# Two-layer attention and expert kernel: first batch of layer two moved into layer one's last pass, routing and expert blocks one group on

## The chip, the cores and the metric

The kernel runs on one core of a Trainium2 chip. The metric is the device time of one execution in microseconds (us); each version is timed in several runs and the median is compared. One execution is also taken with the hardware profiler, and all rows in this document come from such executions. TensorE is called PE, VectorE DVE, ScalarE ACT, GpSimd POOL, and SyncE, whose queue issues plain DMAs, SP.

## The reference

The input x has 4 batches of 512 tokens with 128 features. Two layers follow, each adding an attention and a feed-forward part of the same normalised input:

```python
xn = _layernorm(x, axis=-1)
x = x + _L0_attn_ref(xn, ...) + _L0_ffn_ref(xn, ...)
xn = _layernorm(x, axis=-1)
x = x + _L1_attn_ref(xn, ...) + _L1_ffn_ref(xn, ...)
return x
```

Layer one's attention is linear: sigmoids of Q and K (16 heads of 64), a state KV per head, Q times KV over Q times the sum of K, an output projection, then a residual and a norm with gamma and beta. Its feed-forward part has a shared expert (silu of a gate times an up product, then down) and one of eight experts per token, chosen by the largest logit and fed with the token times a sigmoid score. Layer two's attention is causal softmax attention with 16 query heads of 8 and 4 key heads; queries and keys are scaled to unit length and rotated by position. Its feed-forward part sends each token to the best two of eight experts, weighted by a softmax over their two logits.

## The kernel before, in words

Each engine has its own instruction queue, written out by hand in one function per engine (`sync`, `gpsimd`, `scalar`, `tensor`, `vector`); a queue runs strictly in its written order, and semaphores tie the queues together. So a wait at the head of a queue holds up everything behind it.

**Layer one.** Tokens are handled batch by batch, four chunks of 128 tokens each. A loop over the four batches (in all engine functions, `for b in range(B)`) builds the state (line 957), evacuates it on DVE (1384, 1385), forms denominators on PE (968) and their reciprocals on DVE (1391 to 1403), spreads them over QT (990, 1406), and ends with y (1000). Beside batch b, PE projects batch b+1; beside the last batch it makes the shared expert's gate and up products instead (`shared_unit`), which ACT evacuates (745, 746) and POOL multiplies (655, 657; two operations for each half batch). `shared_down` (917) finishes the shared expert for a batch. Ahead of the last batch stand layer one's expert blocks (`block_matmuls`, `block_acts`, `block_vectors` with l = 0), whose results POOL gathers by token (629), batch by batch.

**The seam.** Layer two's input of a batch is complete when the shared product (`shared_add`, 504), the gathered expert result (1340) and layer one's attention result (`finish0`, 1360 to 1362) are added. `layer_norm1(b, m)` adds the gathered result for m batches and normalises them (1190 to 1199). In the kernel before, DVE does it for batch 0 behind the denominators of the last pass, for batch 1 behind the layout of batch 0, and for batches 2 and 3 together ahead of the first group.

**Layer two's attention** is prepared in pieces, listed in `FIRST` (batch 0) and in `BEHIND` (batches 1 to 3, by the group and score tile behind which each is placed): `x` transposes a batch's normalised input (1016, evacuated by ACT, 694), two `qkv` pieces project it (1029, evacuated by DVE, 1432 to 1437), and six `tr` pieces transpose the laid-out queries and keys (1038, 1043, evacuated by ACT, 702, 706). In between DVE lays the batch out in four steps named in `PACK`: `pack_norm` (1450 to 1456, with thirteen operations on 80 columns), `pack_rotate` (1464 to 1467), `pack_q` (1474, 1475) and `pack_k` (1481 to 1484). Pieces go through one bank of PSUM, so each waits until the one before is evacuated.

Sixteen groups (four batches times four key heads) then run through five score tiles each. For a tile PE makes scores and masks (1058, 1061) one tile ahead, ACT takes the exponential (801), PE multiplies by the values in five steps (`pv_step`, 1076). A group's output is evacuated by ACT (375), transposed in the next group's fourth tile (1088), and divided by DVE (`divide`, 1513, 1515). All output transpositions share a bank, so the one of group g waits for the divide of group g-1. In the second group of a batch the output projection of the batch before follows (1094, 1100, 1522).

**Routing of layer two.** The piece `logits` (1019) needs all four batches; `choose(1)` (1227 to 1246) takes the best two; the piece `ranks` (830, 831) counts; `place(1)` (1250 to 1296) writes the slots. Then POOL scatters the tokens by slot in 32 DMAs (623), and the expert blocks of layer two begin when the scatters have landed. ACT takes the exponential of the logit differences (812) at the end of group 3, where its queue waits until `choose(1)` is done.

**Expert blocks of layer two** (39 blocks) stand in all queues behind group 7 (`BLOCKS_AFTER = 2 * G1`, that is 8 groups). Their weights arrive in one DMA of 3 MB when layer one's blocks and gathers are done (580), and POOL splits the gate and up weights into high and low parts (`split_experts`, four casts 612 and four differences 614) and copies the down weights to where the gate and up weights stood (619). Behind the blocks POOL gathers both results (629, 32 DMAs), the remaining groups run, and DVE adds the weighted results at the start of group 14 (`add_experts`, 1534).

The order of the work is fixed by the queues as written; there is no planner at run time.

Of the kernel before, what the change touches and what calls it, by code (L numbers as in the profile page):

```python
# [13 lines left out]
P = 128  # L14
# [72 lines left out]
def build(nc, x_d, wq_d, wk_d, wvT_d, wfc_d, gamma_d, beta_d, gate_d, shg_d, shu_d, shd_d,  # L87
# [9 lines left out]
    with ctx:  # L97
# [35 lines left out]
        with nc.sbuf_tensor("arenaA_head", [P, 4096], F32), nc.sbuf_tensor("scores_in", [P, 6144], F32) as scores_in:  # L133
            pass
# [6 lines left out]
        pT = arenaA[:, 0:4096].rearrange("p (r n) -> p r n", n=1024)  # L141
        qT = scores_in[:, 0:4096].bitcast(F32R).rearrange("p (t u n) -> p t u n", t=2, n=N)
        kT = scores_in[:, 4096:6144].bitcast(F32R).rearrange("p (t u n) -> p t u n", t=2, n=N)
        xnT1 = arenaA[:, 10240:12288]
        yg2 = arenaA[:, 10240:12288].rearrange("p (c d) -> p c d", d=D)
# [9 lines left out]
        qk = arenaB[:, 0:640]  # L155
        tA = arenaB[:, 640:1280]
        tB = arenaB[:, 1280:1920]
        qpack = arenaB[:, 2048:4096].rearrange("p (h t d) -> p h t d", t=STRIP // HD, d=HD)
        kpack = arenaB[:, 4096:5120].rearrange("p (h r t d) -> p h r t d", r=2, t=STRIP // HD, d=HD)
# [56 lines left out]
        def pair_banks(n):  # L216
# [49 lines left out]
        den_ps, rd3_set = sem("den_ps"), sem("rd3_set")  # L266
# [8 lines left out]
        packed = sem("packed")  # L275
        s_ps, p_set, pv_done = sem("s_ps"), sem("p_set"), sem("pv_done")
# [35 lines left out]
            (4, 0): ("qkv", 2, 1), (6, 0): ("qkv", 3, 0), (6, 1): ("tr", 2, 0), (6, 2): ("qkv", 3, 1),  # L312
# [3 lines left out]
        }  # L316
        PIECES = FIRST + [BEHIND[at] for at in sorted(BEHIND)]
# [6 lines left out]
        def piece_bank(n):  # L324
            return 7 if n > len(FIRST) or n % 2 else 6

        def piece_no(*piece):

            return PIECES.index(piece) + 1

# [93 lines left out]
        def block_matmuls(pe, l):  # L424
# [56 lines left out]
            if l == 0:  # L481
                pe.wait_ge(experts_in[0], 16)
            else:
                pe.wait_ge(experts_set, 1)
# [15 lines left out]

        def shared_add(v, b):
            v.wait_ge(shy_ps, b + 1)
            xb4 = x[:, b * CPB:(b + 1) * CPB, :]
            nc.vector.tensor_tensor(xb4, xb4, bank(5 - b % 2).rearrange("p (c d) -> p c d", c=CPB),
                                    ALU.add).then_inc(shy_out, 1)
# [49 lines left out]
        def _(sp):  # L555
# [24 lines left out]
            sp.dma_start(experts[:], experts1_d).then_inc(experts_in[1], 16)  # L580
# [9 lines left out]
        def _(pool):  # L590
# [16 lines left out]
            def split_experts():  # L607
# [8 lines left out]
                pool.wait_ge(experts_low, 4)  # L616
                downs = experts[:, E * GU:].rearrange("p (e d) -> p e d", e=E)
                places = experts[:, 0:E * GU].rearrange("p (e n) -> p e n", e=E)[:, :, 0:2 * D]
# [995 lines left out]
```

## Time and profile before

| | us |
|---|---|
| median of three runs | 510.02 |
| the three runs | 506.49, 510.02, 515.3 |
| the profiled execution | 507.06 |
| its span, first to last instruction | 504.9 |

| engine | busy, us | share of the span |
|---|---|---|
| PE | 431.5 | 85% |
| DVE | 308.2 | 61% |
| ACT | 230.1 | 46% |
| POOL | 142.4 | 28% |

The profiled execution took 2.2 longer than its span and lies 3 below the median. PE's mean granted clock over the span is 0.927 of 2.4 GHz. Times in rows count from the start of the span. A share of busy time is a mean over stages with different limits; what a stage waits for is read from the stage.

### The profile page before, as it was taken

What the parts mean: (1) busy time and instruction counts of PE and PEld (TensorE: products, weight loads), DVE (VectorE), ACT (ScalarE), POOL (GpSimd) and SP (SyncE); (2) the same over time, 40 slices, a digit from 0 to 9 for tenths busy, and PEclk for the clock granted to TensorE, in tenths of its full rate; (3) what the DMA queues carried; (4) which work ended last, traced back from release to release, by engine and by line L of the source; (5) the groups of instructions that cost most, each with busy time, mean ns of one, the idle gap of its engine ahead of it and who ended that gap; (6) DMA issues with size and microseconds to landing.
All of it is one profiled execution on the core that took longest, in us unless ns stands there. A gap on an engine that the chain in (4) does not pass through costs nothing.

```text
span 504.9 us, 9470 instructions
## 1 busy us (share of the span) xinstructions
PE 431.5 (85%) x3189; PEld 310.4 (61%) x3193; DVE 308.2 (61%) x918; ACT 230.1 (46%) x385; POOL 142.4 (28%) x135
## 2 busy tenths in 40 slices
PE   0797989989997998986455599989889999899995
PEld 0776769669584766766433275555468887555553
DVE  5941484789733666788899874583857777210081
ACT  2352340430525553440043245765656666678873
POOL 1300000005713000688193000477600000377600
PEclk9998999999999999998965786989979999799999
DMA  8990000001100221001600000011123232111111
GB/s 255 363 370 1 1 0 1 2 0 32 54 22 26 80 78 38 22 28 32 256 0 1 1 1 1 28 48 54 42 58 87 84 85 71 43 54 53 48 47 39
DMA packets 37670, 31.62 MB, mean 63 GB/s; under 512 B 4224, under 2 KB 35328, under 8 KB 37376
## 3 DMA queue, kind: packets, MB, share of 16 engines
q1 hardware_dynamic: 31616, 22.20, 13.9%
q0 software_dynamic: 3072, 6.30, 4.2%
q10 hardware_dynamic: 2944, 2.59, 1.7%
q8 instruction: 27, 0.44, 0.4%
q14 instruction: 11, 0.09, 0.1%
HBM read 18.75 MB, written 12.32 MB: 62 GB/s over the span
## 4 chain that ended last, share of the span: by engine, by line
PE 62%; DVE 21%; POOL 6%; issue 5%; DMA 3%; ACT 2%; ACTq 0%; DVEq 0%; POOLq 0%
PE ps L824 8%; POOL sorted_x L623 6%; PE ps L457 6%; PE ps L474 6%; PE ps L1076 6%; PE ps L1058 5%; PE ps L451 4%; PE ps L957 3%; PE ps L1061 3%; PE ps L1000 3%; PE ps L466 3%; DMA arenaA<-in_wfc 3%; PE ps L444 2%; DVE arenaA L1406 2%; PE ps L968 2%
## 5 line engine op out<-in xcount | busy, mean ns | idle before, releaser
L801 ACT ACTIVATE arenaA<-ps 128x1024 f32<-128x1024 f32 x80 | 80.6, 1030 | 47.5 <-PE ps L1061 46.9
L629 POOL DMA_INDIRECT xs<-sorted_y,slot x32 | 31.7, 989 | 123.0 <-DMA sorted_y<-yb 114.3
L715 ACT ACTIVATE arenaA<-ps 128x1024 f32<-128x1024 f32 x32 | 32.8, 1026 | 69.7 <-PE ps L824 69.7
L1076 PE MATMUL ps<-arenaA,arenaC 128*32 128x256 f32 (+2 forms) x640 | 51.4, 419 | 0.0
L623 POOL DMA_INDIRECT sorted_x<-xn,slot x32 | 33.1, 1035 | 61.3 <-DVE slot L1296 51.9
L474 PEld LDWEIGHTS ps<-experts,aT 128*128 128x128 f32 x248 | 34.9, 191 | 20.3 <-issue 18.8
L522 DVE TENSOR_TENSOR act<-sg,ps 128x256 f32<-128x256 f32 x62 | 26.1, 421 | 34.1 <-ACT sg L394 33.1
L1058 PE MATMUL ps<-scores_in 24*128 24x512 f32 (+3 forms) x256 | 43.7, 401 | 3.0 <-ACT scores_in L706 1.5
L623 POOL DMA_INDIRECT sorted_x<-xs,slot x16 | 15.8, 986 | 105.5 <-DVE xs L1412 101.0
L474 PE MATMUL ps<-experts,aT 128*128 x248 | 39.3, 281 | 2.5 <-ACT aT L398 2.5
L824 PE MATMUL ps<-high,low 128*128 128x512 f32 x144 | 39.2, 410 | 0.0
L1058 PEld LDWEIGHTS ps<-scores_in 24*128 24x128 f32 x256 | 22.3, 202 | 24.6 <-issue 16.9
L394 ACT ACTIVATE sg<-ps 128x256 f32<-128x256 f32 x62 | 23.8, 384 | 23.0 <-PE ps L457 11.5
L398 ACT ACTIVATE aT<-ps 128x256 f32<-128x256 f32 x62 | 23.9, 385 | 21.3 <-PE ps L466 21.3
L957 PE MATMUL ps<-xn,arenaA 128*128 128x129 f32 x256 | 31.1, 284 | 1.7 <-DVE lg L1332 1.0
L1513 DVE RECIPROCAL rsum<-ps 128x16 f32<-128x16 f32 x16 | 4.1, 257 | 45.3 <-PE ps L1088 45.2
L957 PEld LDWEIGHTS ps<-xn,arenaA 128*128 128x128 f32 x256 | 30.5, 200 | 1.9 <-issue 1.9
L1061 PE MATMUL ps<-maskb,identb 128*128 128x128 bf16 x256 | 30.6, 237 | 0.0
L824 PEld LDWEIGHTS ps<-high,low 128*128 128x128 f32 x144 | 26.5, 189 | 5.6 <-ACT arenaB L746 0.2
L1000 PEld LDWEIGHTS ps<-arenaB,arenaA 128*128 128x128 f32 x256 | 29.1, 192 | 0.3
L1000 PE MATMUL ps<-arenaB,arenaA 128*128 128x128 f32 x256 | 29.2, 275 | 0.0
L524 DVE TENSOR_TENSOR act<-act,ps 128x256 f32<-128x256 f32 x62 | 26.1, 421 | 2.1
(195 smaller groups left out, 847.6 us busy)
## 6 DMA issues: line engine op xcount, KB each, us to landing
experts<-in_experts SPq DMA_DIRECT2D x2, 3072.0 KB, 14.6
xb<-sorted_x SPq DMA_DIRECT2D x62, 64.0 KB, 1.8
sorted_y<-yb SPq DMA_DIRECT2D x62, 64.0 KB, 1.6
sorted_x<-zero SPq DMA_DIRECT2D x1, 2496.0 KB, 23.9
sorted_x<-zero SPq DMA_DIRECT2D x1, 1472.0 KB, 17.0
x<-in_x SPq DMA_DIRECT2D x4, 256.0 KB, 6.2
out_x<-x SPq DMA_DIRECT2D x4, 256.0 KB, 2.3
const<-in_const ACTq DMA_DIRECT2D x1, 640.0 KB, 10.5
```

The lines of the kernel that those rows point to most:

```text
L457: out = nc.tensor.matmul(bank(2 + t % 2), x_part[:, t % 2, :].bitcast(F32R), w[:].bitcast(F32R)[:, bass.ds(at[t], GU)], start=first, stop= ...
L474: last = nc.tensor.matmul(bank(6 + t % 2)[:, 0:D], aT[:, t % 2, a * P:(a + 1) * P], experts[:, bass.ds(at[t] + (down0 + a * D), D)], start ...
L623: pool.indirect_dma_start(out=xs_dr[l][:, :], out_offset=bass.IndirectOffsetOnAxis(slot[l + k][:, c:c + 1], 0), in_=src(c), in_offset=None ...
L629: pool.indirect_dma_start(out=dst(c), out_offset=None, in_=y_dr[l][:, :], in_offset=bass.IndirectOffsetOnAxis(slot[l + k][:, c:c + 1], 0)) ...
L715: nc.scalar.activation(dst, pair_banks(n), fn).then_inc(unit_out, 1)
L801: nc.scalar.activation(pT[:, n % 4, :].rearrange("p (a n) -> p a n", a=2), pair_banks(n), ACT.Exp, scale=float(1.0 / np.sqrt(np.float32(HD ...
L824: out = nc.tensor.matmul(dst, lhs.bitcast(F32R), rhs.bitcast(F32R), start=first, stop=last)
L957: last = nc.tensor.matmul(dst, Ks[:, i, u * P:(u + 1) * P], xn[:, b * CPB + i, :], start=(i == 0), stop=(i == CPB - 1))
L1000: last = nc.tensor.matmul(bank(4)[:, i * D:(i + 1) * D], QT[:, b % 2, u, i * P:(i + 1) * P], kvw[:, u, :], start=(u == 0), stop=(u == PAIR ...
L1058: nc.tensor.matmul(banks[:, bk, col:col + w], kT[rows, b % 2, g // 2, kc * P:(kc + 1) * P], qT[rows, b % 2, 2 * (g // 2) + hh // 2, kc * P ...
L1061: last = nc.tensor.matmul(banks[:, bk, col:col + P], identb[:], maskb[:], start=False, stop=(hh, kc, bk, col) in TILES[t][-2:])
L1076: last = nc.tensor.matmul(bank(4 + gi % 2)[VW * hh:VW * hh + VW, q0:q1], v9[:, b * CPB + kc, g, :], pT[:, (gi * NT + t) % 4, c0:c0 + q1 - q0],
```

## The change

Seven things change, all in the order of the queues and the rooms in memory.

1. PE makes `shared_down(0)` right behind layer one's blocks. DVE adds it ahead of the last batch's evacuation and does `layer_norm1(0, 1)` ahead of the denominators.
2. PE's pieces `x`, `qkv`, `qkv` of batch 0 go into the last pass of layer one. The two `qkv` pieces of batches 0, 1 and 2 are evacuated by ACT (three activations each), no longer by DVE.
3. DVE lays batch 0 out in the last pass, ahead of y's residual. The room for it is the expert weights' tile; so the expert weights of layer two are loaded later (behind the last transposition of batch 0), as 2 MB of gate and up weights, and the down weights follow in a strided DMA where POOL copied them before.
4. PE transposes batch 0 behind the shared products 1 to 3, and its first scores no longer wait for all adds.
5. The second batch's layout begins behind group 0; `layer_norm1(2, 2)` stands behind it (DVE, group 1, third tile) and ahead of the first `divide`.
6. The pieces `x` of batches 2 and 3 move from group 1 to group 3, `logits` from group 1 to group 4, `ranks` and `place` from group 2 to group 4. The exponential on ACT at the end of group 3 keeps its place and its wait.
7. The blocks stand behind nine groups (`BLOCKS_AFTER = 2 * G1 + 1`). The third batch's `qkv` (group 9), layout (groups 9 and 10) and transpositions (group 11) stand behind the blocks.

```diff
         BEHIND = {
-            (0, 1): ("x", 1), (0, 2): ("qkv", 1, 0), (0, 3): ("qkv", 1, 1), (1, 2): ("x", 2), (1, 3): ("x", 3),
-            (1, 4): ("logits",), (2, 1): ("tr", 1, 0), (2, 2): ("tr", 1, 1), (2, 3): ("ranks",), (2, 4): ("tr", 1, 2),
...
+            (0, 2): [("x", 1)], (0, 3): [("qkv", 1, 0)], (0, 4): [("qkv", 1, 1)],
+            (2, 1): [("tr", 1, 0)], (2, 2): [("tr", 1, 1)], (2, 3): [("tr", 1, 2)], (2, 4): [("tr", 1, 3)],
+            (3, 0): [("tr", 1, 4)], (3, 1): [("tr", 1, 5)], (3, 3): [("x", 2)], (3, 4): [("x", 3)],
+            (4, 0): [("logits",)], (4, 3): [("ranks",)], (4, 4): [("qkv", 2, 0)], (5, 0): [("qkv", 2, 1)],
...
+            (9, 1): [("qkv", 3, 0)], (9, 4): [("qkv", 3, 1)],
+            (11, 0): [("tr", 3, 0)], (11, 1): [("tr", 3, 1)], (11, 2): [("tr", 3, 2), ("tr", 3, 3)],
+            (11, 3): [("tr", 3, 4), ("tr", 3, 5)],
         }
...
         PACK = {(0, 4): (1, 0), (1, 0): (1, 1), (1, 1): (1, 2), (1, 2): (1, 3),
-                (4, 0): (2, 0), (4, 4): (2, 1), (5, 0): (2, 2), (5, 1): (2, 3),
-                (6, 2): (3, 0), (6, 4): (3, 1), (7, 0): (3, 2), (7, 4): (3, 3)}
-        BLOCKS_AFTER = 2 * G1
+                (5, 1): (2, 0), (5, 2): (2, 1), (5, 4): (2, 2), (6, 0): (2, 3),
+                (9, 4): (3, 0), (10, 0): (3, 1), (10, 1): (3, 2), (10, 2): (3, 3)}
+        BLOCKS_AFTER = 2 * G1 + 1
...
+        QKV_BY_ACT = (0, 1, 2)
...
-            sp.dma_start(experts[:], experts1_d).then_inc(experts_in[1], 16)
+            sp.wait_ge(piece_ps, piece_no("tr", 0, 5))
+            sp.wait_ge(v_set, 1)
+            sp.dma_start(experts[:, 0:E * GU], experts1_d[:, 0:E * GU]).then_inc(experts_in[1], 16)
...
+                if b == B - 1:
+                    layer_norm1(0, 1)
                 v.wait_ge(den_ps, b + 1)
...
                 if b == B - 1:
-                    shared_add(v, 0)
-                    layer_norm1(0, 1)
+                    for step in pack_steps:
+                        step(0)
...
-            layer_norm1(2, 2)
             for gi in range(GROUPS):
...
+                    if (gi, t) == (4, 3):
+                        place(1)
                     if (gi, t) in PACK:
                         q, step = PACK[gi, t]
                         pack_steps[step](q)
-                    if (gi, t) == (2, 4):
-                        place(1)
+                    if (gi, t) == (1, 2):
+                        layer_norm1(2, 2)
```

## Rows read from the trace of the kernel before

**Rows 1.** Stages: us, sum; busy (instructions) of PE, PEld, DVE, ACT, POOL; clock.
```profile
core 0: us, PE busy (x) PEld busy (x) DVE busy (x) ACT busy (x) POOL busy (x), PEclk, DMA share, GB/s
211.00:218.10 7.10, 7.10 (x58) 5.59 (x57) 6.82 (x7) 4.83 (x6) 6.26 (x6) 1.00 0.06 18
218.10:224.10 6.00, 4.65 (x23) 2.81 (x24) 4.96 (x8) 1.76 (x3) 5.53 (x6) 1.00 0.08 24
225.84:236.18 10.34, 6.39 (x58) 6.20 (x56) 9.82 (x26) 0.68 (x1) 9.11 (x9) 1.00 0.10 27
263.30:286.10 22.80, 10.97 (x60) 6.25 (x60) 20.01 (x73) 6.85 (x7) 5.98 (x4) 0.60 0.00 1
275.64:283.82 8.18, 3.41 (x24) 1.87 (x20) 7.67 (x38) 1.34 (x2) 0.00 (x0) 0.71 0.00 0
286.90:298.50 11.60, 11.60 (x115) 6.92 (x115) 10.85 (x28) 7.40 (x9) 0.00 (x0) 0.94 0.01 2
301.07:312.12 11.05, 11.05 (x74) 6.04 (x73) 3.85 (x14) 5.34 (x7) 0.00 (x0) 0.50 0.01 1
321.30:363.00 41.70, 39.35 (x374) 22.07 (x376) 25.89 (x73) 26.37 (x34) 32.24 (x32) 0.92 0.15 49
367.10:434.68 67.58, 64.97 (x390) 52.35 (x391) 48.82 (x156) 40.33 (x119) 0.00 (x0) 0.95 0.26 74
434.68:467.30 32.62, 32.55 (x316) 18.46 (x316) 2.33 (x7) 24.15 (x30) 23.21 (x25) 0.90 0.18 50
467.30:473.88 6.58, 6.58 (x77) 3.53 (x76) 0.55 (x2) 5.39 (x7) 5.05 (x6) 1.00 0.19 55
```

**Rows 2.** The chain that ended last, ahead of layer two's blocks: start, us, what.
```profile
362.86 2.32 DMA sorted_x<-xn,slot
365.20 1.86 DMA xb<-sorted_x
```

**Rows 3.** DVE's timeline: evacuation, the norm of batch 0, choosing, the last slot.
```profile
208.48 0.42 DVE L1385 COPY arenaB<-ps 128x256 f32<-128x256 f32 x1
...
229.22 1.96 DVE L1183 SCALAR_TENSOR_TENSOR nt<-ny,nv 128x4 f32<-128x4 f32 x1
231.22 0.16 DVE L1184 TENSOR_TENSOR nt<-nt,ny 128x4 f32<-128x4 f32 x1
...
233.98 1.11 DVE L1185 SCALAR_TENSOR_TENSOR ny<-nt,ny 128x4 f32<-128x4 f32 x1
...
301.18 0.29 DVE L1493 COPY lg<-ps 128x128 f32<-128x128 f32 x1 [2.19 <-PE ps L1019]
...
305.27 0.17 DVE L1246 TENSOR_TENSOR wts<-top 128x16 f32<-128x16 f32 x1
...
320.31 0.17 DVE L1296 CAST slot<-first 128x16 int32<-128x16 f32 x1
```

**Rows 4.** PE's timeline: a shared product, the first scores, the logits.
```profile
223.13 1.95 PE L917 MATMUL ps<-shdn,arenaA 128*128 128x128 f32 x16
...
263.38 0.50 PE L1058 MATMUL ps<-scores_in 24*128 24x512 f32 x2 [0.83 <-ACT scores_in L706]
...
296.18 4.96 PE L1019 MATMUL ps<-wg,arenaA 128*128 128x8 f32 x32
```

**Rows 5.** POOL's timeline: shared products, splitting the expert weights; idle time before in brackets.
```profile
209.20 1.29 POOL L655 TENSOR_TENSOR arenaA<-arenaC,arenaB 128x512 f32<-128x512 f32 x1 [3.00 <-ACT arenaB L746]
...
229.87 1.29 POOL L655 TENSOR_TENSOR arenaA<-arenaC,arenaB 128x512 f32<-128x512 f32 x1
...
251.78 1.68 POOL L612 CAST high<-experts 128x1024 fp32r<-128x1024 f32 x1 [10.15 <-DMA experts<-in_experts]
...
265.10 2.34 POOL L614 TENSOR_TENSOR low<-experts,high 128x1024 fp32r<-128x1024 f32 x1
```

**Rows 6.** DVE's timeline: one layout step of batch 0 and of batch 1.
```profile
254.04 2.71 DVE L1475 TENSOR_TENSOR arenaB<-arenaB 128x512 fp32r<-128x512 f32 x1
...
296.88 0.69 DVE L1475 TENSOR_TENSOR arenaB<-arenaB 128x512 fp32r<-128x512 f32 x1
```

**Rows 7.** ACT's timeline: the exponential behind group 3.
```profile
322.01 0.22 ACT L812 ACTIVATE wts<-wts 128x16 f32<-128x16 f32 x1
```

More of the change, by code:

```diff
@@ L687, in take_piece @@
             def take_piece(piece):
+                if piece[0] == "qkv" and piece[1] in QKV_BY_ACT:
+                    take_qkv(piece[1], piece[2])
                 if piece[0] not in ("x", "tr"):
@@ L779, in _ @@
                 nc.scalar.activation(kvw.rearrange("p (a u) d -> p a (u d)", a=2), ps[:, 4:6, :], ACT.Copy).then_inc(kvw_out, 1)
-                units(3, 8)
+                if more:
+                    units(3, 8)
+                else:
+                    take_piece(("x", 0))
+                    units(3, 4)
+                    take_piece(("qkv", 0, 0))
+                    take_piece(("qkv", 0, 1))
+                    units(4, 8)
+            sc.wait_ge(pool_set, 5)
+            nc.scalar.activation(v9[:, 0:CPB, :, 0:HD], first_v, ACT.Copy).then_inc(v_set, 1)
+            for j in range(6):
+                take_piece(("tr", 0, j))
             sc.wait_ge(y_ps, B)
-            for piece in FIRST:
-                if piece == ("tr", 0, 0):
-                    sc.wait_ge(shy_ps, B)
-                take_piece(piece)
             for gi in range(GROUPS):
@@ L805, in _ @@
                     before = divmod(n - 1, NT)
-                    if before in BEHIND and t > 0:
-                        take_piece(BEHIND[before])
-                if (gi, NT - 1) in BEHIND:
-                    take_piece(BEHIND[gi, NT - 1])
+                    if t > 0:
+                        for piece in BEHIND.get(before, ()):
+                            take_piece(piece)
+                for piece in BEHIND.get((gi, NT - 1), ()):
+                    take_piece(piece)
                 if gi == G1 - 1:
@@ L1005, in _ @@
-            pe.wait_ge(layer1_in, 48)
             def fill_piece(piece):
                 n = piece_no(*piece)
-                before = n - 1 if n > len(FIRST) else n - 2
-                if before > 0:
+                before = n - 2 if beside(n) else n - 1
+                if before > 0 and n > 3:
                     pe.wait_ge(piece_out, before)
@@ L1141, in _ @@
                         wo_matmuls(b - 1)
[L1142 to L1143 removed]
+                    for piece in BEHIND.get((gi, t), ()):
+                        fill_piece(piece)
                 if gi + 1 == BLOCKS_AFTER:
@@ L1362, in finish0, with take_qkv @@
                 link(V.tensor_tensor(xb4, xb4, zt[:], ALU.add))
+            def take_qkv(b, i):
+                src = bank(piece_bank(piece_no("qkv", b, i)))[:, 0:2 * 192].rearrange("p (c n) -> p c n", c=2)
+                qk = qk_of(b)
+                tick(V.tensor_copy(qk[:, i * 256:(i + 1) * 256].rearrange("p (c n) -> p c n", c=2), src[:, :, 0:128]))
+                tick(V.tensor_copy(qk[:, 512 + i * 64:512 + (i + 1) * 64].rearrange("p (c n) -> p c n", c=2),
+                                   src[:, :, 128:160]))
+                c0 = b * CPB + 2 * i
+                for k in range(2):
+                    last = V.tensor_copy(v9[:, c0 + k, :, 0:HD], src[:, k, 160:192].rearrange("p (g d) -> p g d", g=G1))
+                    if k == 0:
+                        tick(last)
+                last.then_inc(piece_out, 1)
@@ new lines, in pack_rotate @@
+            def pack_rotate(b):
+                qk, tA, tB = (pack_room(b)[:, i * 640:(i + 1) * 640] for i in range(3))
+                if b == 0:
+                    v.wait_ge(rope_in, 16)
+                cc, ss = const[:, K_CC:K_CC + nn * HD], const[:, K_SS:K_SS + nn * HD]
+                hf = HD // 2
+                tick(V.tensor_tensor(tA, qk, cc, ALU.mult))
+                tick(V.tensor_tensor(heads(tB)[:, :, 0:hf], heads(qk)[:, :, hf:HD], heads(ss)[:, :, 0:hf], ALU.mult))
+                link(V.tensor_tensor(heads(tB)[:, :, hf:HD], heads(qk)[:, :, 0:hf], heads(ss)[:, :, hf:HD], ALU.mult))
+                link(V.tensor_tensor(tA, tA, tB, ALU.add))
@@ L1487, in take_piece @@
             def take_piece(piece):
-                if piece[0] in ("x", "tr"):
+                if piece[0] in ("x", "tr") or piece[0] == "qkv" and piece[1] in QKV_BY_ACT:
                     return
@@ L1540, in add_experts @@
                     sync()
-            v.wait_ge(sh_act, 2 * B)
-            for piece in FIRST:
-                take_piece(piece)
-            shared_add(v, 1)
-            for step in pack_steps:
-                step(0)
-            shared_add(v, 2)
-            shared_add(v, 3)
+            for b in range(1, B):
+                shared_add(v, b)
             layer_norm1(1, 1, CPB)
             finish0(B - 1)
-            layer_norm1(2, 2)
             for gi in range(GROUPS):
```

360 lines of the change are left out of this document (191 added, 169 removed), and 4 rows, old and new, of the table BEHIND.

## The prediction

> **What bounds the kernel now.** I read the stage table first, then the chain of waits, then the timelines of DVE, POOL, PE and ACT around the seam between the layers. Times are microseconds from the start of the span.
>
> The stage table shows a seam that PE doesn't fill: from 263.30 to 286.10 it is busy 10.97 of 22.80, at a granted clock of 0.60, while DVE is busy 20.01 [rows 1]. So DVE's queue bounds the seam. The chain shows what bounds the next stage: scatters on POOL, the last one's landing (2.32) and the first block load (1.86) stand directly ahead of the expert blocks [rows 2]. The start of the blocks therefore hangs on the end of routing: the last slot is written at 320.48 [rows 3], 32 scatters take 41.70, the blocks begin at 367.10 and end at 434.68 [rows 1]. From the end of routing to the end of the blocks it is 114.2. Behind the blocks the span has 70.2 left, 32.62 of them to the start of group 12 [rows 1].
>
> So the question is not when the first batch's attention starts but when routing ends. I follow DVE's queue from 198.73, where the first blocks are done.
>
> **The first batch inside layer one's last pass.** One shared product (16 matmuls, 1.95) now precedes the pass and moves it by 1.8 [rows 4]: the last copy of DVE's evacuation, which ended at 208.90 [rows 3], ends at 210.7. Behind it stands the first norm, now ahead of the denominators. It took 10.34 before [rows 1], and 4.7 of this is waiting: six operations on four columns took from 229.22 to 235.13, 5.9, where one that ran free took 0.16 with a step of 0.2, 1.2 in all [rows 3]; POOL ran four shared products of 1.3 meanwhile [rows 5]. Bare, the norm costs 5.7. Its new place meets the four products that began at 209.20 [rows 5] and now run from 211.05 to about 216.5. The add and the statistics take the first two microseconds of this, so I count 2.8 of waiting: 219.2.
>
> The denominator chain costs 7.1 [rows 1]: 226.3. Before, its casts and sums met only gathers; now POOL's next four products stand at 222.0 to 227.2 (four gathers of 1.3 behind the first four). No row shows these five operations beside a product. The bounds are nothing and one product for each of three (3.9); I take 3.6, because the nearest rows, DVE's layout beside POOL's splitting, alternate one for one: 2.71 against 0.69 for the same line [rows 6]. 229.9. The eight products with QT read PSUM; they cost 6.0 as before [rows 1], 235.9. PE's pieces (x, two qkv) wait for the norm, but PE ends them before the chain does; their evacuation on ACT, where DVE spent 1.3, is hidden.
>
> The layout of a batch costs 11.6 (stage 286.90 to 298.50, 28 operations, POOL idle) [rows 1]. It meets the last four products; I count 1.5, between nothing and the norm's 4.7: 249.1, its query part 248.0. PE has y (7.3) and three shared products done by 248.6. Six transposition pieces with ACT between (0.8 each) give first scores at 254.3, where they began at 263.38 [rows 4]. That is what the change wins, 9 of PE's seam, and the routing doesn't see it.
>
> **Second batch, last norms.** DVE goes on with zt and its statistics, three adds (4.0 together), the second norm (5.7, 258.8) and the closing of layer one (3.3). Group 0 costs PE a bare group, 6.6 [rows 1], a table load 1.3, one x and two qkv pieces 2.4, and 1.6 of ACT between them: the second batch's qkv is complete at 266.2. There its layout begins, 11.6 bare. The expert weights now wait for the transpositions (253.6); 3 MB took 10.2, the wait ahead of POOL's first split [rows 5]; for the 2 MB I take 7.4, between 6.7 and 10.2. So POOL splits from 261.1 for some 15.5 (eight operations, one cast 1.68, one difference 2.34 [rows 5]): now beside the second batch's layout, of which thirteen operations are small. At the norm's rate, three for two POOL operations, that costs 6.9; the bounds are nothing and 10.5 (what the splitting cost DVE before: 17.0 from 252.5 to 269.5 for 6.5 of work). Layout 284.8.
>
> Only then comes the double norm (8.18 [rows 1]): 293.0, and behind it the first divide, 293.6. PE has been waiting: its transposition in group 2 needs the packed queries (283.7), the output transposition behind it the divide. What DVE saved and what waits for POOL nearly cancel, while this norm ended at 283.82 before [rows 1], because the second layout stood behind it.
>
> From 293.6 to the logits PE has 1.4 groups, four transposition and two x pieces, 14.1 at full clock, and I add 2.5 for a start at half clock: 310.2, where it was 296.18. The logits take 4.96 [rows 4]: 315.2. Choosing took 4.3 (301.18 to 305.44) [rows 3].
>
> **A wait that comes with the move.** At the end of group 3 ACT waits for the choice (an exponential of 0.22 stood at 322.01, long after the choice, without a wait [rows 7]). With logits in group 4, every exponential of group 4 is queued behind that wait, and PE's third score tile of the group waits for the first of them. So after the logits: choice 4.3, two activations 1.3, then 6.7 of PE at half clock up to the ranks, 12.4 in all; without the wait it would be 7.9 (11.05 before [rows 1], less three transpositions of 1.05). Placing takes 8.1 (ranks began at 312.12 and took 0.3, the last slot was written at 320.48) [rows 1, 3]: routing ends at 335.7, **15.2 later** than before. From the ranks (327.6) PE has four and a half groups to go, some 40 with their pieces, so it stands ready at 367; the blocks can start 46.6 after routing's end, at 382. The extra group costs nothing there.
>
> **Behind the blocks.** Groups 9, 10, 11 instead of 8 to 11: three times 6.58 [rows 1], output projection 1.8, two qkv pieces 2.6 and six transpositions 3.6, a half-clock start 2.4. The third batch's layout starts with its second qkv piece (13.9 after the blocks) and takes 10.7 to its queries; PE arrives at group 11's first transposition 2.3 earlier. Three pieces in one bank wait for an evacuation, 0.7 each. Sum 34.5, against 32.62 for four groups: **2.0 later** in round numbers. The bounds are a whole group won (8.4 of group 8, less 2) and 6 lost. The gathers (40.5) end well ahead of group 14, as before. The other new waits find their events past: POOL's second gather waits for the third batch's qkv (14 after the blocks; the first 16 gathers take 20), and behind the strided copy of the down weights, which goes from POOL (1.9) to SP's queue, stand only block loads, some 90 later.
>
> **Sum.** 15.2 + 2.0 = 17.2 on a profiled execution of 507.06 (span 504.9 and 2.2 around it): **524.3**. The three runs of before have a median of 510.02, 3 above; I stay with the profiled time.
>
> **Rivals.**
> A, *POOL doesn't hold DVE*: all four waits (2.8, 3.6, 1.5, 6.9) fall on POOL or nowhere. Routing then ends at 320.9 and the time is 524.3 - 14.8 = 509.5, not slower by what a measurement can tell. For it: POOL's products cost nothing before while DVE read PSUM; against it: 1.96 for an operation of 0.16 [rows 3], 2.71 for 0.69 [rows 6]. It decides at the second layout: by 278 if true. In the Trainium skill, SBUF — State Buffer, "Who interferes with whom", says that the pair of ports is locked by whichever starts first, so that POOL could equally be the one that waits; by that rule alone the sum would be rival A's. In this trace it was DVE that waited, in both stretches.
> B, *the tail gives the group back*: batch three's layout is ready in time and seven groups cost 6.4 less than eight: 524.3 - 2.0 - 6.4 = 515.9. For it: a plain group is 6.58; against it: 11.6 of layout between two points that PE passes 8 apart.
> A and B together give 501.1, the one way to a faster kernel; it needs routing to end near 321 and the tail to win a group, and even that is only 1.2%.
> C, *PE stays at half clock up to the logits*: the 14.1 then cost some 22, as the stretch from 301.07 to 312.12 ran at 0.50 though PE was never idle [rows 1]. 5.3 more: 529.6. The rule in the Trainium skill, TensorE: Matmul & The Clock Gate, "Part 1", is that the slow clock is the default and that activity releases it; after two long waits it speaks for C. The 0.60 between 263.30 and 286.10 agrees.
>
> **How the numbers follow.** Forecast (517 to 529) 0.45; C 0.15; A 0.21; B 0.11; A and B or better 0.08. Range 506 to 533: from A with a little of the tail won, to C with the tail's worst half; the forecast's own range is 517 to 529. A measurement of this kernel tells about 2% from no change, 10 us. Slower by over 2%: the forecast, C and a little of B, 0.62; within: A, most of B, 0.30; faster: 0.08.
>
> **What would show it.** Right: first scores near 254; DVE's layout operations of the second batch stretched while POOL splits; PE idle in group 2 until the divide; the double norm ending about 293; ACT idle through the choice; scatters starting near 336; PE idle some 15 ahead of the blocks; the tail from the blocks' end near 72. Wrong: scatters starting before 325, or a tail under 66.

## The result and the profile after

The changed kernel is slower: a median of 531.02 us over four executions (533.95, 530.12, 531.93, 524.2) against 510.54 for the kernel before beside it, a ratio of 1.038 with a 95% interval of 1.023 to 1.053. The prediction was 524.3 in a range of 506 to 533. Some executions of each kernel keep TensorE at its half clock for longer than others; ratios leave these out, medians don't, and five of the profiles read below are of such executions (the changed kernel's first, e4_early, e5_early_tail, e8_all and e9_early_hold). The changed kernel's first profile (533.95, span 532.1) is therefore read beside its second. The batches are called first, second, third and last here; the description of the change, the prediction and the expectation of e3_tail call the last one the third. "Double norm" is the norm of the third and the last batch, taken in one, which some expectations call the norm of the second batch.

The stage table of the changed kernel: first norm of the first batch, denominators, layout of the second batch, double norm, choice up to the ranks, blocks, and the tail in four parts (to the last batch's transpositions; to group 12; two more stretches).

```profile
core 0: us, PE busy (x) PEld busy (x) DVE busy (x) ACT busy (x) POOL busy (x), PEclk, DMA share, GB/s
210.28:218.86 8.58, 6.36 (x63) 4.02 (x62) 8.06 (x27) 5.26 (x7) 7.22 (x7) 1.00 0.03 8
218.78:228.24 9.46, 6.33 (x24) 5.35 (x24) 9.25 (x8) 4.75 (x11) 8.54 (x8) 0.82 0.08 22
266.05:283.93 17.88, 8.90 (x98) 4.93 (x96) 17.12 (x27) 8.44 (x10) 8.81 (x5) 0.84 0.20 60
283.93:292.10 8.17, 5.45 (x38) 2.48 (x36) 7.66 (x39) 3.24 (x4) 0.00 (x0) 0.71 0.01 2
312.73:323.75 11.02, 5.50 (x45) 3.25 (x45) 3.85 (x14) 4.82 (x7) 0.00 (x0) 0.55 0.00 0
377.87:444.94 67.07, 64.62 (x391) 52.27 (x392) 49.28 (x156) 40.10 (x119) 0.00 (x0) 0.95 0.26 75
444.94:469.46 24.52, 20.85 (x181) 11.73 (x181) 13.12 (x35) 13.05 (x14) 17.38 (x17) 0.86 0.18 47
469.46:484.25 14.79, 12.73 (x69) 8.04 (x69) 1.72 (x7) 7.03 (x10) 11.18 (x12) 0.50 0.20 52
484.25:507.00 22.75, 22.75 (x144) 11.42 (x144) 0.55 (x2) 10.90 (x12) 3.15 (x4) 0.50 0.05 13
507.00:532.10 25.10, 19.62 (x214) 11.04 (x213) 12.66 (x45) 13.01 (x15) 0.00 (x0) 0.91 0.15 43
```

Set against [rows 1]: the blocks begin at 377.87 where they began at 367.10 (10.8 later), take 67.07 where they took 67.58, and are followed by 87.2 where 70.2 followed. So 10.8 of the 27.2 that the span grew lie ahead of the blocks and 17.0 behind them. In the second profile of the same kernel (span 524.0) the blocks begin at 379.94, take 66.84 and are followed by 77.2: 12.8 ahead, 7.0 behind. The reader should look at the last three parts of the tail: at 0.50 TensorE is fully busy from 484.25 to 507.00, so nothing is waiting there, it is only slow.

TensorE's timeline of the changed kernel, its idle time in brackets:

```profile
283.24 1.09 PE L1002 MATMUL ps<-const,arenaB 128*128 128x128 f32 x4 [8.84 <-DVE arenaB L1476]
292.74 1.09 PE L1147 MATMUL ps<-const,arenaC 128*128 128x128 f32 x4 [3.36 <-DVE arenaB L1587]
308.88 3.85 PE L983 MATMUL ps<-wg,arenaA 128*128 128x8 f32 x32
318.25 0.79 PE L1117 MATMUL ps<-scores_in 24*128 24x384 f32 x4 [5.52 <-ACT arenaA L853]
323.75 0.22 PE L883 MATMUL ps<-ohb,trib 128*128 128x128 bf16 x1
339.69 1.09 PE L1147 MATMUL ps<-const,arenaC 128*128 128x128 f32 x4 [6.07 <-DVE x L1594]
377.87 0.91 PE L466 MATMUL ps<-const,xb 128*128 128x128 f32 x2 [6.10 <-DMA xb<-sorted_x]
469.46 1.08 PE L1002 MATMUL ps<-const,arenaB 128*128 128x128 f32 x4 [3.67 <-DVE arenaB L1476]
```

These are the waits in order: for the second batch's layout (8.84), for the first divide (3.36), for the exponential behind the choice (5.52), for the first batch's output addition, which stands behind the third batch's layout norm on DVE (6.07), for the sorted rows (6.10), and for the last batch's layout (3.67). The logits come at 308.88 where they came at 296.18 [rows 4]. ACT's own wait for the choice, behind them:

```profile
317.07 0.22 ACT L865 ACTIVATE wts<-wts 128x16 f32<-128x16 f32 x1 [9.06 <-DVE wts L1304]
```

The last slot, on DVE:

```profile
331.95 0.17 DVE L1354 CAST slot<-first 128x16 int32<-128x16 f32 x1
```

It ends 11.6 after the 320.48 of [rows 3], and the blocks follow by the same chain as in [rows 2]:

```profile
373.72 2.28 DMA sorted_x<-xn,slot
376.02 1.80 DMA xb<-sorted_x
```

DVE's timeline in the second batch's layout shows the queue beside POOL's splitting of the expert weights (260.69 to 275.0):

```profile
269.41 2.26 DVE L1239 TENSOR_SCALAR ny<-nt 128x80 int32<-128x80 int32 x1
271.70 0.98 DVE L1241 SCALAR_TENSOR_TENSOR nt<-ny,nv 128x80 f32<-128x80 f32 x1
272.72 2.40 DVE L1242 TENSOR_TENSOR nt<-nt,ny 128x80 f32<-128x80 f32 x1
275.15 0.24 DVE L1243 SCALAR_TENSOR_TENSOR ny<-nt,ny 128x80 f32<-128x80 f32 x1
...
275.70 0.24 DVE L1242 TENSOR_TENSOR nt<-nt,ny 128x80 f32<-128x80 f32 x1
```

POOL's timeline of the same stretch, two of its eight operations:

```profile
267.53 1.65 POOL L641 CAST high<-experts 128x1024 fp32r<-128x1024 f32 x1
...
272.67 2.35 POOL L643 TENSOR_TENSOR low<-experts,high 128x1024 fp32r<-128x1024 f32 x1
```

The same operation costs 2.40 while POOL splits and 0.24 once it is done. The layout took 17.88; it took 11.60 with POOL idle [rows 1].

### The profile page after: what moved, and what is told of

It is laid out like the page before. It is cut to its first block, busy times and chain, and to the rows that moved or that the text cites. A ratio compares the mean times of both kernels' runs of the same rounds, so it can differ in the third digit from the quotient of the medians.

```text
span 532.1 us, 9470 instructions
## 1 busy us (share of the span) xinstructions
PE 448.4 (84%) x3189; PEld 318.0 (60%) x3193; DVE 301.8 (57%) x894; ACT 234.3 (44%) x404; POOL 140.8 (26%) x134
## 4 chain that ended last, share of the span: by engine, by line
PE 61%; DVE 21%; POOL 6%; issue 4%; ACT 4%; DMA 3%; ACTq 0%; DVEq 0%; POOLq 0%
PE ps L877 7%; POOL sorted_x L648 6%; PE ps L479 6%; PE ps L1135 6%; PE ps L496 6%; PE ps L1117 5%; PE ps L1100 4%; PE ps L473 4%; PE ps L1120 3%; PE ps L1047 3%; PE ps L488 3%; DMA arenaA<-in_wfc 2%; DVE arenaA L1538 2%; PE ps L466 2%; PE ps L966 1%
## 5 line engine op out<-in xcount | busy, mean ns | idle before, releaser
L1135 PE MATMUL ps<-arenaA,arenaC 128*32 128x256 f32 (+2 forms) x640 | 57.7, 464 | 0.0
L1117 PE MATMUL ps<-scores_in 24*128 24x512 f32 (+3 forms) x256 | 47.6, 434 | 10.1 <-ACT arenaA L853 7.3
L1117 PEld LDWEIGHTS ps<-scores_in 24*128 24x128 f32 x256 | 24.6, 223 | 35.2 <-issue 19.6
L1120 PE MATMUL ps<-maskb,identb 128*128 128x128 bf16 x256 | 32.8, 251 | 0.0
L1100 PE MATMUL ps<-arenaB,arenaA 128*128 128x128 f32 x256 | 30.7, 283 | 0.9 <-DVE arenaA L1538 0.9
L1100 PEld LDWEIGHTS ps<-arenaB,arenaA 128*128 128x128 f32 x256 | 30.5, 199 | 1.4 <-issue 1.2
L877 PE MATMUL ps<-low,high 128*128 128x512 f32 x96 | 27.4, 436 | 0.0
```

The lines of the kernel that those rows point to most:

```text
L877: out = nc.tensor.matmul(dst, lhs.bitcast(F32R), rhs.bitcast(F32R), start=first, stop=last)
L1100: last = nc.tensor.matmul(bank(4)[:, i * D:(i + 1) * D], QT[:, b % 2, u, i * P:(i + 1) * P], kvw[:, u, :], start=(u == 0), stop=(u == PAIR ...
L1117: nc.tensor.matmul(banks[:, bk, col:col + w], kT[b % 2][rows, g // 2, kc * P:(kc + 1) * P], qT[b % 2][rows, 2 * (g // 2) + hh // 2, kc * P ...
L1120: last = nc.tensor.matmul(banks[:, bk, col:col + P], identb[:], maskb[:], start=False, stop=(hh, kc, bk, col) in TILES[t][-2:])
L1135: last = nc.tensor.matmul(bank(4 + gi % 2)[VW * hh:VW * hh + VW, q0:q1], v9[:, b * CPB + kc, g, :], pT[:, (gi * NT + t) % 4, c0:c0 + q1 - q0],
```

## The experiments

Twelve runs were made, in four lots; the kernel before, run beside each lot, had medians of 508.14, 507.96, 508.39 and 507.48. "Slot" is the end of the last slot on DVE, "blocks" the start of layer two's blocks, "tail" the time from their end to the end of the span, all in the profiled execution. Three runs have no ratio: too few of their executions could be compared.

| run | slot | blocks | tail | span | median | ratio to before, 95% |
|---|---|---|---|---|---|---|
| after_again | 334.2 | 379.9 | 77.2 | 524.0 | 529.35 | 1.047 (1.036 to 1.058) |
| e1_choice | 327.9 | 372.5 | 83.0 | 522.3 | 526.31 | none |
| e2_split | 330.5 | 376.1 | 80.3 | 524.2 | 526.51 | 1.036 (1.025 to 1.046) |
| e3_tail | 334.3 | 382.0 | 60.9 | 509.8 | 516.25 | 1.020 (1.011 to 1.030) |
| e4_early | 304.2 | 356.0 | 85.9 | 507.6 | 511.91 | none |
| e5_early_tail | 315.0 | 379.2 | 63.7 | 509.7 | 500.87 | 0.985 (0.980 to 0.990) |
| e6_layout | 335.5 | 383.2 | 65.7 | 515.8 | 525.21 | 1.037 (1.029 to 1.046) |
| e7_three | 320.1 | 367.9 | 61.5 | 496.3 | 504.0 | 0.994 (0.989 to 0.998) |
| e8_all | 303.4 | 378.2 | 65.1 | 510.2 | 502.24 | 0.987 (0.984 to 0.991) |
| e9_early_hold | 304.7 | 365.1 | 82.9 | 513.6 | 515.6 | none |
| e10_layout7 | 302.5 | 361.4 | 63.7 | 490.6 | 495.9 | 0.979 (0.973 to 0.984) |
| e11_layout7_wo | 301.7 | 358.9 | 60.8 | 485.4 | 495.44 | 0.976 (0.969 to 0.984) |

**The changed kernel again.** No edit.

> The changed kernel once more, beside the others on the same chip. In the first profile of it the last slot was written at 332.1, the blocks ran from 377.9 to 444.9, group 12 began 39.3 behind them (32.6 in the kernel before) and the span ended 87.2 behind them, 38 of it at half clock. Theory (the stalls are set by the order of the queues): slot, blocks and group 12 agree within 2. The end agrees only if the half clock comes back; if it is chance, the tail is 72 to 78 and the span 517 to 523.

Slot and blocks came within some 2 us of the first profile. Group 12 began 35.8 behind the blocks, 3.5 earlier than the 39.3 expected; the tail is 77.2, in the lower of the two ranges, and the span 1 above its range. So 10 us of the 87.2 are not in every execution.

**The choice's wait alone.**

```diff
-                if gi == G1 - 1:
+                if gi == G1:
                     sc.wait_ge(top_set, 2)
```

> The exponential of the logit differences, with its wait for the choice, stands at the end of group 4 instead of group 3 on ACT. Theory (ACT's queue holds PE through the choice): PE's idle 5.5 behind the logits goes, the ranks come 3.5 to 5 earlier, the last slot is written at 327 to 329 instead of 332, and the blocks start as much earlier (373 to 374.5). Rival (what holds group 4 is DVE's choice itself, which the ranks need anyway): slot and blocks within 1 of the changed kernel.

TensorE's timeline of this run has no idle time between logits and ranks:

```profile
309.31 4.16 PE L983 MATMUL ps<-wg,arenaA 128*128 128x8 f32 x32
319.53 0.22 PE L883 MATMUL ps<-ohb,trib 128*128 128x128 bf16 x1
```

Ranks 319.53 against 325.79 in the unedited kernel beside it (the 5.52 of idle time are gone), the slot 6.3 earlier, the blocks 7.5 earlier. The new wait that the prediction named is real; it was priced at 4.5 and is worth 6.3 here, some of it the clock (0.50 from 320 to 330 in the unedited kernel, 0.66 and 1.00 from 310 to 330 here).

**POOL's split held until the double norm is written.**

```diff
+            pool.wait_ge(xn_done[1], B)
             split_experts()
```

> POOL splits the expert weights of layer two only when the double norm is done; nothing else changes. Theory (POOL's splitting holds DVE): the second batch's layout falls from 17.9 to 11.6 to 12.5, the first divide comes at 286 to 287 instead of 292.6, the last slot at 326 instead of 332 and the blocks at 372. Rival (the layout is long for another reason, its own waits): 17.9 stays and only POOL's splitting moves. Second rival (the lock only moves on): the layout is short but choosing and placing grow by what it saved.

DVE's timeline of this run, the layout with POOL idle:

```profile
265.25 0.83 DVE L1450 TENSOR_TENSOR arenaB<-arenaB 128x640 f32<-128x640 f32 x1 [5.50 <-ACT arenaC L753]
...
267.72 0.24 DVE L1243 TENSOR_TENSOR nt<-nt,ny 128x80 f32<-128x80 f32 x1
...
276.50 0.36 DVE L1487 CAST arenaB<-arenaB 128x384 fp32r<-128x384 f32 x1
```

The layout takes 11.6 (265.25 to 276.86) instead of 17.9, and the first divide starts at 284.87 where it started at 293.1. So POOL did hold DVE. The second rival is out: the split ended at 298.8, ahead of the logits (305.74). But the slot is only 3.7 earlier, at 330.5 and not at 326: TensorE ran from 290 to 300 at 0.50, and 8.2 at the divide became 3.7 at the slot.

**The last batch's layout ahead of the blocks, its transpositions spread.**

```diff
-            (9, 1): [("qkv", 3, 0)], (9, 4): [("qkv", 3, 1)],
-            (11, 0): [("tr", 3, 0)], (11, 1): [("tr", 3, 1)], (11, 2): [("tr", 3, 2), ("tr", 3, 3)],
-            (11, 3): [("tr", 3, 4), ("tr", 3, 5)],
+            (7, 4): [("qkv", 3, 0)], (8, 0): [("qkv", 3, 1)],
+            (9, 1): [("tr", 3, 0)], (9, 3): [("tr", 3, 1)], (10, 0): [("tr", 3, 2)], (10, 3): [("tr", 3, 3)],
+            (11, 0): [("tr", 3, 4)], (11, 2): [("tr", 3, 5)],
...
-                (9, 4): (3, 0), (10, 0): (3, 1), (10, 1): (3, 2), (10, 2): (3, 3)}
+                (8, 0): (3, 0), (8, 1): (3, 1), (8, 2): (3, 2), (8, 4): (3, 3)}
```

> The third batch's qkv pieces (groups 7 and 8) and layout (group 8) stand ahead of the blocks, its six transpositions one by one in groups 9 to 11. Theory (in the tail PE waits for the layout behind the blocks): DVE lays out while the scatters run, the 3.7 and the four waits of 0.7 go, group 12 begins 31 to 33 behind the blocks instead of 39.3. If the long half clock came from that wait, the tail is 69 to 71 in all and the span 514 to 517; rival (the half clock has another cause): it stays in some executions, with a tail of 75 to 82. The blocks start within 2 of the changed kernel.

The stage table of the whole tail of this run:

```profile
448.93:471.00 22.07, 22.05 (x230) 12.87 (x230) 1.79 (x5) 18.04 (x23) 15.29 (x16) 1.00 0.19 49
471.00:509.80 38.80, 33.24 (x368) 18.64 (x368) 13.79 (x49) 24.55 (x29) 15.30 (x17) 1.00 0.21 57
```

A granted clock of 1.00 throughout, and 60.9 instead of 77.2: below all that was expected, and 9.3 below the kernel before. The tail does give the group back, once its waits are gone.

**The same layout, the transpositions left together in group 11.** Only the lines of `qkv` and of the layout above change.

> Splits the tail run in two: the last batch's projection pieces go to the end of group 7 and the start of group 8 and its layout into group 8, while the six transpositions stay together at the start of group 11, as in the changed kernel. Theory: the wait of 3.4-3.7 us for the late layout, with the waits for the evacuations right behind it, is what precedes TensorE's half clock; with the layout done long before, the transpositions wait only for evacuations (four times 0.7), the granted clock stays over 0.9 behind them, and the tail from the end of the blocks to the end is 61-65. Rival: the bunched transpositions, with their evacuation waits alone, bring the half clock too; then the stretch behind them runs at 0.5 for 10 us or more and the tail is 69-80. Both expect the blocks at 378-383.

Stage tables of the two kernels around the same six transpositions (first row) and the 9.45 behind them (second row); here with the early layout:

```profile
467.97:477.55 9.58, 7.45 (x72) 4.79 (x68) 0.55 (x2) 7.17 (x11) 7.19 (x8) 1.00 0.19 51
477.55:487.00 9.45, 9.45 (x108) 4.70 (x108) 0.55 (x2) 6.87 (x8) 7.26 (x8) 1.00 0.21 56
```

And in the changed kernel's second profile:

```profile
468.21:482.55 14.34, 12.28 (x68) 7.76 (x69) 1.78 (x7) 7.03 (x10) 10.99 (x12) 0.57 0.20 54
482.55:492.00 9.45, 9.45 (x76) 4.54 (x76) 0.00 (x0) 5.00 (x6) 5.93 (x7) 0.64 0.19 51
```

The same instructions with the same evacuation waits of 0.7 take 9.58 at 1.00 and 14.34 at 0.57; what stood ahead of the second was 3.42 of idle time for the layout. The late layout precedes the half clock, as the theory said; the tail is 65.7, just above the 61 to 65 expected. That holds for the profiled execution, the shortest of its kernel; the other three were 5 to 12 us longer, and whether the bunched transpositions bring the half clock in those is open.

**Double norm and routing early again**, with nine groups ahead of the blocks (the lines that come in; those they replace are in the change).

```diff
+            (1, 2): [("x", 2)], (1, 3): [("x", 3)], (1, 4): [("logits",)],
+            (2, 1): [("tr", 1, 0)], (2, 2): [("tr", 1, 1)], (2, 3): [("ranks",)], (2, 4): [("tr", 1, 2)],
+            (3, 0): [("tr", 1, 3)], (3, 1): [("tr", 1, 4)], (3, 3): [("tr", 1, 5)],
...
+            layer_norm1(2, 2)
             for gi in range(GROUPS):
...
-                    if (gi, t) == (4, 3):
+                    if (gi, t) == (2, 4):
                         place(1)
```

> This run puts the order of the second batch back as it was: its norm stands ahead of the groups, its projection pieces and the logits inside group 1, the ranks and places inside group 2, and the layout of layer two's second batch, whose transpositions move to (2,1) up to (3,3), stays ahead of the groups. The rest of the change stays, nine groups ahead of the blocks among it. My theory, that the move of norms and routing behind the layout is what makes the slots late: the norm runs from about 260 to 270-275 beside GpSimd's split, the logits come at 275-285, the last slot at 300-312 instead of 332-334, and TensorE has its nine groups done before the sorted rows come back or within 2 us of them, so that the blocks start with no idle of TensorE ahead of them, at 362-369; the late layout now holds TensorE by 12 to 17 us at its first transposition in group 2 instead of 9. With the tail as it is in the changed kernel (77 to 87) the span ends at 507 to 521. Rival, that the slots are late because layer two's first batch was put inside layer one at all: the last slot stays at 325 or later and the blocks start at 372 or later.

DVE's timeline in the norm, now beside the split, and TensorE's at the blocks:

```profile
268.51 0.17 DVE L1244 SCALAR_TENSOR_TENSOR ny<-nt,ny 128x8 f32<-128x8 f32 x1
268.71 2.19 DVE L1242 SCALAR_TENSOR_TENSOR nt<-ny,nv 128x8 f32<-128x8 f32 x1
```
```profile
356.01 0.41 PE L467 MATMUL ps<-const,xb 128*128 128x128 f32 x2 [1.19 <-issue]
```

The slot is 30 earlier, as expected, and the blocks are 24 earlier, more than expected, although the norm took 17.3 for 8.2. The 12 to 17 us expected ahead of the second batch's transpositions did not come: TensorE waited 8.71 for the norm and no more than 0.72 from there to group 5. The tail kept its half clock (85.9).

**Early routing and early last layout together.** Both edits.

> Both repairs together: the second batch's norm and routing early as in the run before this one, and the last batch's layout and transpositions early and spread as in the tail run (which ended 60.9 us after the blocks). If the two stages are independent, the blocks start at 364-372 (the last batch's projection pieces, some 3 us of TensorE, now stand ahead of them), take 67 and are followed by 61: span 492 to 500, time 494 to 502, under the kernel before by 1 to 3%. Rival, that TensorE's half clock only moves elsewhere when one stall goes: blocks over 70 us or the tail over 65, time 505 or more.

The median, 500.87, lies in the expected range: faster than the kernel before by 1.5%.

**Choice, split and tail together**, the change's order of the routing kept. The three edits above.

> All three small repairs at once, with the change's order of the routing kept: the wait for the choice moved one group on, GpSimd's split held until the norm of the second batch is written, and the last batch's layout and transpositions early. If the gains add, the last slot is at 333-334 less 6 for the choice and less 3-4 for the split, 323-326; the blocks start at 368-372 (TensorE itself ends its ninth group at 366 to 369), take 67 and are followed by 61: span 496-500, time 498-502, against a kernel before at 508. Rival, that choice and split lie on the same wait and share one gain: last slot at 327-328, blocks at 373-376, time 503-507.

The slot (320.1) and the blocks (367.9) came below their ranges, and the tail (61.5) as expected, in a profile of the shortest of ten executions (498.12); the median, 504.0, is 2 over its range. That is the rival's time, but the slot is far from the rival's 327 to 328: the gains of choice and split add. Three small edits take back all of the loss, and the slot is where it was before the change [rows 3], with the routing still behind the layout.

**The split held until the second batch is laid out**, on top of early routing and early last layout; and **the same with the late last layout**.

```diff
+            pool.wait_ge(packed, 4)
             split_experts()
```

> Early norm and routing, early last layout with spread transpositions, and one line more: GpSimd holds its split of the expert weights until layer two's second batch is laid out. Where GpSimd's split stood beside it, the second batch's norm took 17.3 us (259.5 to 276.8) with 8-column operations of 2.2 us instead of 0.17. If that split is what held it, the norm takes 8.2 us and the layout after it 11.6, so the layout ends at about 279 instead of 288, the last slot comes at 294-297 instead of 304, TensorE's wait ahead of the second batch's transposed rows falls from 8.7 us to under 2, and TensorE ends its nine groups at 347-352. The split then runs from 280 to 295, far ahead of the blocks. Blocks from 348-353, 67 long, 61 behind them: span 476 to 482, time 478 to 485, or 4.5 to 6% under the kernel before. Rival, that the wait only moves (TensorE without work at half clock elsewhere, or the blocks waiting for their sorted rows): blocks not before 356 and 490 us or more.

> The same without the repair of the last batch: early norm and routing and the held split, the late layout and bunched transpositions of the changed kernel kept. If the tail is a stage by itself, it costs 10 to 20 us over the run beside it less 3 us of projection pieces that stand behind the blocks again: time 488 to 502, with TensorE at 0.5 for 15 us or more right behind the last batch's first transposition. Rival, that an early layout gains nothing once the routing is early: within 3 us of the run beside it.

Both missed their times; the first, with 502.24 and blocks at 378.2, came out as its rival had it. In the first the norm's operations ran at 0.17 again, but the slot came at 303.4, not 294 to 297: TensorE ran at 0.50 to 0.55 from 280 to 320 and waited 4.2 for the choice. And it stood ahead of the blocks. TensorE's and DVE's timelines of this run:

```profile
378.18 0.66 PE L467 MATMUL ps<-const,xb 128*128 128x128 f32 x2 [7.36 <-issue]
```
```profile
375.64 0.69 DVE L1477 CAST arenaB<-arenaB 128x1024 fp32r<-128x1024 f32 x1
376.37 0.69 DVE L1478 TENSOR_TENSOR arenaB<-arenaB 128x512 fp32r<-128x512 f32 x1
376.97 0.25 DVE L1587 RECIPROCAL rsum<-ps 128x16 f32<-128x16 f32 x1
```

The profile names no releaser ("issue"), the last scatter had been issued at 343.87, but the division of group 7 stood behind the last batch's layout on DVE and ended just before. The other runs with the layout in group 8 (e3_tail, e5_early_tail, e6_layout, e7_three) have the same 7.4 ahead of their blocks. The second run has a tail of 82.9 and a median 13 above the first, but its shortest execution (505.92) is only 5 above the first's (500.95). So the early layout gains beside early routing too, and how much stays open.

**The last batch's layout one group earlier**, to test that reading, and **the third batch's layout behind the output addition**.

```diff
-            (7, 4): [("qkv", 3, 0)], (8, 0): [("qkv", 3, 1)],
+            (6, 1): [("qkv", 3, 0)], ..., (7, 1): [("qkv", 3, 1)], ...
...
-                (8, 0): (3, 0), (8, 1): (3, 1), (8, 2): (3, 2), (8, 4): (3, 3)}
+                (7, 2): (3, 0), (7, 3): (3, 1), (7, 4): (3, 2), (8, 0): (3, 3)}
```

The second of the two has this besides:

```diff
-                (5, 1): (2, 0), (5, 2): (2, 1), (5, 4): (2, 2), (6, 0): (2, 3),
+                (5, 2): (2, 0), (5, 3): (2, 1), (5, 4): (2, 2), (6, 0): (2, 3),
```

> In the runs with the last batch's layout in group 8, TensorE stood 7.4 us ahead of the blocks, where the run with early routing and the late layout had 1.2. My theory: the layout (11.6 us of VectorE) stood in VectorE's queue ahead of group 7's division, and the blocks wait for that division. Here the projection pieces stand at (6,1) and (7,1) and the layout at (7,2) up to (8,0), the rest as in the run with all three repairs (early norm and routing, held split, early last layout). If the theory holds, the division of group 7 comes within 2 us of its transpositions, the idle ahead of the blocks is 1-2 us, and the time falls by 5-7 from that run's 501-502: 494-497. Rival, that the layout delays group 6's division and the pieces of the third batch by as much: idle of over 3 us in group 7 or 8, time 499 or more.

> The run beside it with one thing more: the third batch's layout starts one tile later, behind the first batch's output addition, for which TensorE stood 3.9 to 6.1 us in group 5 (the layout's norm was ahead of that addition in VectorE's queue). If this wait is all there is, 3 to 5 us less than the run beside it: 490-494. Rival, that the layout's norm now stands ahead of group 4's division and TensorE waits for that as long: no difference over 1.5 us.

The first of the two, on TensorE:

```profile
326.37 1.09 PE L1148 MATMUL ps<-const,arenaC 128*128 128x128 f32 x4 [3.96 <-DVE x L1595]
...
361.36 0.41 PE L466 MATMUL ps<-const,xb 128*128 128x128 f32 x2 [1.19 <-ACT arenaC L397]
```

The idle time ahead of the blocks fell from 7.36 to 1.19 and the median to 495.9, as expected: the reading holds. In the second the 3.96 went, and this came instead:

```profile
333.72 1.11 PE L1003 MATMUL ps<-const,arenaB 128*128 128x128 f32 x4 [6.11 <-DVE arenaC L1432]
```

The wait moved to the evacuation of the last batch's first `qkv` piece, which now stands behind the third batch's layout on DVE; group 4's division, which the rival named, is not waited for. The medians are the same (495.9 and 495.44), as the rival had it, but the shortest executions are 5.3 apart (492.47 and 487.21), as the theory had it. Whether the second edit gains anything stays open. Both versions are faster than the kernel before, by about 2%, and their medians lie some 6% under the changed kernel's.

## Why the prediction was right, and where it wasn't

**The sign and the place.** The change wins at the start of layer two's attention and loses at the routing. First scores were predicted at 254.3 and came at 252.8; nothing behind profits from it, since the blocks hang on the last slot.

**DVE's queue, step by step** (predicted, then measured in the first profile): norm of the first batch at 219.2, 218.9; denominators at 229.9, 228.2; layout at 249.1, 247.0; second norm at 258.8, 256.3; the second batch's qkv at 266.2, 266.05; its layout at 284.8, 283.9; double norm at 293.0, 292.1. The wait for POOL in that layout was set at 6.9 and was 6.3 (17.9 less 11.6). That is against rival A, and the held split shows it by removal. In the Trainium skill, SBUF — State Buffer, "Who interferes with whom", says that the one that issues first takes the shared ports for its whole instruction. The trace agrees in that form: DVE's operations of 0.24 arrive while one of POOL's nearly gapless 2.36 is running and wait, and POOL is held only once (a cast of 1.65 where the others took 1.04). The prediction drew from the rule that POOL could as well be the one that pays; here that was so for one of its eight operations.

**From the divide to the slot.** Logits were predicted at 310.2 and began at 308.9; they took 3.85 instead of 4.96. The new wait was there (ACT waited 9.06, TensorE 5.52 of it), but logits to ranks took 11.0 instead of 12.4, so ranks came at 323.75 (327.6 predicted) and the slot at 332.1 (335.7). The term of 15.2 was 11.6, and 13.7 in the second profile. Rival C did not happen: TensorE was at 0.66 between 290 and 300 and at 1.00 between 300 and 310, in both profiles.

**Ahead of the blocks** the prediction saw 15 of idle time; it was 6.1. Not all of group 5 ran freely: TensorE waited 6.07 there for the output addition behind the third batch's layout. That wait is hidden, because the sorted rows come later still.

**The tail is the term that was most mis-sized.** Predicted were 34.5 from the blocks' end to group 12 and 2.0 in all; measured were 39.3 and 17.0, in the second profile 35.8 and 7.0. The prediction had the wait for the layout (2.3, measured 3.4 to 3.7) and the evacuation waits of 0.7. What it lacked is what they do to the clock: from the first transposition TensorE ran at 0.50 for 37 us in one profile, until 507, and at 0.57 and 0.64 over the next 24 us in the other. The prediction counted 2.4 for a half-clock start behind the blocks and nothing for one here. The three parts are the whole span, so the measured sum closes: 507.06 + 10.8 - 0.5 + 17.0 is 534.4 for the execution of 533.95, and 507.06 + 12.8 - 0.7 + 7.0 is 526.2 for that of 525.84. That the second lies 1.5 from the forecast is in part luck: the forecast had 3.1 too much up to the blocks' end (15.2 for 12.1) and 5.0 too little behind it.

**Rival B** was wrong for this kernel and right for its repair: with the layout done in time the tail is 60.9, 9.3 under before. All six profiles with the late layout have tails of 77 to 87, all seven with the early one 61 to 66.

**What the loss consists of.** It isn't the order by itself. With the routing behind the layout but choice, split and last layout repaired, the kernel is no slower than before (0.994); routing put back early beside the early last layout gives 0.985 to 0.987, and the last layout out of the division's way 0.979. Not tried: the repaired tail in the kernel before without the early first batch. So how much of the 2% the early first batch carries, and how much nine groups and an early last layout would give alone, stays open.

## What to carry to other kernels

When work moves across a queue written by hand, list what each engine must pass to reach it: here an exponential of 0.22, a split of weights and a layout each stood ahead of something on the path, and each cost 4 to 16 us that no busy share shows. A short wait of TensorE isn't priced by its length: look at the granted clock of the stretch behind it. And repair one wait at a time with a profile of each, since two repairs here only moved the wait along DVE's queue.

## What the runs showed of the hardware

A DVE operation on eight columns took 2.19 beside POOL's splitting and 0.17 free of it, thirteen times as long; one on eighty columns 2.40 and 0.24. Each lost about 2 us, so the loss does not go by the operation's size. Not every operation pays it: the one directly ahead of the 2.19 took 0.17. The granted clock fell to its lower level (0.50, 1.2 GHz) behind an idle stretch of 3.4 to 3.7 us that was followed by several of 0.7, and stayed at or near it for 24 and for 37 us in which TensorE waited for nothing longer than 0.7; the same instructions without the first wait ran at 1.00. The length of the wait alone does not tell how long the half clock lasts: behind the 7.44 of idle time ahead of e3_tail's blocks the clock was 0.50 from 382.04 to 386.00 and 1.00 from 390 to 400. What decides between the two was not tested. In the Trainium skill, TensorE: Matmul & The Clock Gate, "Part 1", calls the slow clock the default, released by activity; the fall behind the wait agrees, but the stretch from 484.25 to 507.00, 22.75 busy of 22.75 at 0.50, shows that a TensorE that never waits may still be kept there.
